# Graph network with mixture layers: storing counted blocks in the order they are made, and copying them to their homes later

**Profiler page.** One profiled execution on the slowest core, in us unless ns is written; L12 is line 12 of the kernel. 1 busy time (PEld: TensorE's weight loads), 2 busy tenths in 40 slices (PEclk: granted clock), 3 DMA queues, 4 the chain that ended last, 5 costly groups with the idle time before them and its releaser, 6 DMA issues. The chain is left out here.

```text
span 5257.1 us, 79533 instructions
## 1 busy us (share of the span) xinstructions
PE 3681.3 (70%) x22692; PEld 2854.5 (54%) x22694; DVE 2398.2 (46%) x7724; ACT 1353.4 (26%) x3470; POOL 1730.1 (33%) x1822
## 2 busy tenths in 40 slices
PE   4410166665399998544466658879899877977998
PEld 2310044442288864322345547749788756856877
DVE  6930155555521120899445541244322354554672
ACT  0000255450022223344333323315322200000122
POOL 4777676661677730000477740000000000001010
PEclk6555577776589999555677768859899988988999
DMA  2000233331100013122333320017300023323310
GB/s 98 19 3 3 54 100 97 97 97 24 37 4 3 3 58 147 40 54 55 85 105 105 105 57 12 2 48 223 90 0 0 2 88 105 128 93 109 126 42 24
DMA packets 283683, 334.69 MB, mean 64 GB/s; under 512 B 221632, under 2 KB 231830, under 8 KB 281936
## 3 DMA queue, kind: packets, MB, share of 16 engines
q1 hardware_dynamic: 213840, 212.31, 12.9%
q0 software_dynamic: 69632, 119.86, 9.1%
HBM read 252.41 MB, written 79.59 MB: 63 GB/s over the span
## 5 line engine op out<-in xcount | busy, mean ns | idle before, releaser
L1027 POOL DMA_INDIRECT rows<-table,meta_src x440 | 416.2, 946 | 781.3 <-PEq L1096 647.6
L415 POOL DMA_INDIRECT slots_src<-meta_dst,row_src x440 | 431.5, 981 | 261.2 <-issue 133.8
L2175 PEld LDWEIGHTS ph<-yT,w 128*128 128x128 f32 x4048 | 488.4, 193 | 41.2 <-issue 32.1
L2175 PE MATMUL ph<-yT,w 128*128 (+1 forms) x4048 | 503.7, 278 | 7.4 <-ACTq L2206 4.4
L1027 POOL DMA_INDIRECT rows<-table,meta_dst x440 | 416.2, 946 | 190.7 <-issue 100.8
L2222 ACT ACTIVATE h<-ph,b 128x128 f32<-128x128 f32 x1000 | 285.9, 368 | 704.1 <-PE pm L2180 610.6
L415 POOL DMA_INDIRECT slots_dst<-pay,row_dst x416 | 402.3, 967 | 186.4 <-issue 126.5
L2253 DVE TENSOR_TENSOR hm<-h,pm 128x512 f32<-128x512 f32 x200 | 137.4, 687 | 632.8 <-ACT h L2222 632.8
L1090 PE MATMUL pacc<-rows,oh 128*128 128x256 f32 x880 | 303.9, 499 | 174.0 <-DMA rows<-table,meta_src 155.0
L1560 PE MATMUL po<-parts,block 128*128 128x256 f16 (+1 forms) x3750 | 418.6, 273 | 1.1 <-DVEq L1639 1.1
L2195 PE MATMUL po<-w,hm 128*128 128x256 f32 x1600 | 398.8, 392 | 0.6 <-DVE hm L2253 0.6
(11 more groups left out here) (430 smaller groups left out, 5846.8 us busy)
## 6 DMA issues: line engine op xcount, KB each, us to landing
block<-cells_src SPq DMA_DIRECT2D x75, 800.0 KB, 4.4
block<-cells_dst SPq DMA_DIRECT2D x50, 800.0 KB, 4.3
table<-row SPq DMA_DIRECT2D x25, 896.0 KB, 3.6
cells_src<-stage SPq DMA_DIRECT2D x652, 32.0 KB, 1.5
cells_dst<-turned SPq DMA_DIRECT2D x25, 800.0 KB, 5.4
w<-in_f_w SPq DMA_DIRECT2D x4, 2048.0 KB
rows<-table,meta_dst POOLq DMA_INDIRECT x440
slots_src<-meta_dst,row_src POOLq DMA_INDIRECT x440, 2.1
```

The lines of the kernel that those rows point to most:

```text
L415: pool.indirect_dma_start(out=S.slots, out_offset=bass.IndirectOffsetOnAxis(ap=S.row[:, c:c + 1], axis=0), in_=pay[:, c, :], in_offset=Non ...
L1027: pool.indirect_dma_start(out=rows[:, slot, :], out_offset=None, in_=table, in_offset=bass.IndirectOffsetOnAxis(ap=idx[:, n, field:field + ...
L2175: mm = pe.matmul(ph[g % 2][:, j, :], w1[:, c, n * P:(n + 1) * P], k.yT[:, c, ds(t * P, P)], start=(c == 0), stop=(c == KC - 1))
```

**Starting point.**

| what | before |
|---|---|
| time, median of 3 runs (lowest to highest) | 5257.61 us (5257.57 to 5259.25) |
| the profiled execution's own time | 5258.89 us |
| its span | 5257.1 us |
| first and last store of the counting stage start at | 2135.6 and 2539.0 us |
| first typed gather starts at | 2542.93 us |
| VectorE busy, 2234 to 2366 us (inside the counting stage) | 118.92 of 132 us |
| GpSimd busy, 2628 to 2891 us (inside the typed gathers) | 199.02 of 263 us |
| DMA engines' mean busy share, 2366 to 2541 us and 2628 to 2891 us | 0.26 and 0.37 |
| granted TensorE clock, the same two stretches | 0.50 and 0.76 |

**Task.**

```python
def _L2_gnn_ref(x, edge_index, W, b):
    h = jnp.einsum('nd,od->no', x, W) + b
    row, col = (edge_index[0], edge_index[1])
    msgs = h[col]
    out = jax.ops.segment_sum(msgs, row, num_segments=h.shape[0])
    return out
...
    # second layer: sums of gathered rows by (node, edge type), divided by their count
    index = row * N_EDGE_TYPE + edge_type
    gathered = x[col]
    sums = jax.ops.segment_sum(gathered, index, num_segments=num_segments)
```

**Change tried.** The counting stage no longer looks up homes. SyncE stores each group of four blocks with one DMA, in the order in which they are made, to a new DRAM tensor `segments`. A new program, `bring_home`, runs on SyncE beside the typed gathers: it reads the home of each block and starts one DMA of 32 KB from `segments` to `cells_src` for each, 652 in all, and waits for them at the end of that stage.

```diff
@@ count_cells, scalar
-            wait(act, stored[g % STAGES], g // STAGES * 64)
+            wait(act, stored[g % STAGES], g // STAGES * 16)
@@ count_cells, sync
         for g in range(GROUPS):
-            if g % 2 == 0:
-                m = min(2, GROUPS - g)
-                home = loaded(k, mybir.EngineType.SP, T.home[0:1, 4 * g:4 * (g + m)], 0, BLOCKS - 1)
             sp.wait_ge(free, BANKS + g + 1)
-            for j in range(4):
-                sp.dma_start(cells[:, ds(home[g % 2 * 4 + j], 1), :],
-                             stage[:, g % STAGES, j * P:(j + 1) * P].unsqueeze(1)).then_inc(stored[g % STAGES], 16)
+            sp.dma_start(cells[:, 4 * g:4 * g + 4, :],
+                         stage[:, g % STAGES, :].rearrange("p (j q) -> p j q", j=4)).then_inc(stored[g % STAGES], 16)
         for i in range(STAGES):
-            sp.wait_ge(stored[i], 64 * len(range(i, GROUPS, STAGES)))
+            sp.wait_ge(stored[i], 16 * len(range(i, GROUPS, STAGES)))
+def bring_home(k, T, segments, cells):
+    SETS = 4
+    moved = [k.dma_sem(f"cells_moved{i}") for i in range(SETS)]
+
+    def sync(sp):
+        for s in range(0, BLOCKS, LOT):
+            home = loaded(k, mybir.EngineType.SP, T.home[0:1, s:min(s + LOT, BLOCKS)], 0, BLOCKS - 1)
+            for j in range(len(home)):
+                sp.dma_start(cells[:, ds(home[j], 1), :], segments[:, s + j:s + j + 1, :]).then_inc(moved[(s + j) % SETS], 16)
+        for i in range(SETS):
+            sp.wait_ge(moved[i], 16 * len(range(i, BLOCKS, SETS)))
+    return {"sync": sync}
@@ typed_aggregate
-        run(k, {"gpsimd": gpsimd, "tensor": tensor, "scalar": scalar, "vector": vector})
+        run(k, {"gpsimd": gpsimd, "tensor": tensor, "scalar": scalar, "vector": vector}, beside)
@@ build
+        segments = k.dram("segments", [P, BLOCKS, P], F16)
...
-                span.phase(count_cells(k, c, T, keys, locals_, by_src_cells))
+                span.phase(count_cells(k, c, T, keys, locals_, segments))
...
-            typed_aggregate(k, meta_s, bt_s, table7.rearrange("n (t d) -> (n t) d", t=NTYPE), inv, acc)
+            typed_aggregate(k, meta_s, bt_s, table7.rearrange("n (t d) -> (n t) d", t=NTYPE), inv, acc,
+                            bring_home(k, T, segments, by_src_cells))
```

More of the change, by code:

```diff
@@ L1029, in gather_rows, with typed_aggregate @@
             in_offset=bass.IndirectOffsetOnAxis(ap=idx[:, n, field:field + 1], axis=0)).then_inc(got[slot // half], 16)
-def typed_aggregate(k, meta, btile, table, inv, acc):
+def typed_aggregate(k, meta, btile, table, inv, acc, beside):
     nc = k.nc
```

**Outcome.** Faster: a run takes 0.88% less time than it did.

| | before | after |
|---|---|---|
| time, median | 5258.34 us (5257.57 to 5259.25, 4 runs) | 5212.06 us (5211.62 to 5212.62, 4 runs) |
| ratio, 95% interval | | 0.9912 (0.9895 to 0.9929) |
| the profiled execution's span | 5257.1 us | 5210.2 us |
| last store of the counting stage starts | 2539.0 us | 2490.8 us |
| first typed gather starts | 2542.93 us | 2494.94 us |

The kernel is 46.3 us faster, within the range given. The first typed gather starts 48.0 us earlier, and all else up to the end takes 1.1 us more (span less start of the first gather: 2714.2 before, 2715.3 after).

A forecast was written before the change was run, and what follows sets the result against it. SyncE's stores and VectorE's masks were taken to pace counting, GpSimd the typed gathers. The first gather starting 43 us earlier, about 40 us with VectorE idle time, and copies hidden beside the gathers, gave 5217 us, between 5203 and 5248 us.

The forecast's parts named there:

- the range given: Whole kernel: 5217 us predicted, between 5203 and 5248 us; faster by over 0.2% at 0.84.
- SyncE's rate was the brake: Counting stage: SyncE starts 652 stores at 0.62 us each with the reading of homes, 2.47 us per group of four.
- the gain comes in two parts, at the masks and at the end: Counting stage: stores cost little while masks are made, most at the end; VectorE ends up to 25 us earlier.
- The size: First typed gather: moves from 2542.93 to about 2500 us, 43 us, or about 40 us with some VectorE idle time.
- some 3 us of VectorE idle time for table reads: Counting stage: some VectorE idle time left for table reads, lowering the gain from 43 to about 40 us.
- nine groups left to evict: End of counting stage: some nine groups close after the last matmul, 1.42 us each, about 13 us.
- The price of a copy: Typed gather stage: 652 copies on SyncE at 0.62 us each take 403 us.
- 145 us: Typed gather stage: the copies end some 145 us before the gathers, which take 550 us.
- 0.84 us: Typed gather stage: a copy could take 0.84 us without showing, as GpSimd paces at 1.25 us per gather.
- The way to a slower kernel, copies that crowd the gathers: Typed gathers: DRAM-to-DRAM copies crowd their transfers, 57 us more, about 5273 us; slower given 0.09.
- 0.13 us: Typed gathers: assumed lengthening of each of 440 gathers by crowding copies, 57 us in all.

**Why the prediction was right, and what it sized wrongly.**

The main cause: before, SyncE was the slowest engine of the counting stage. It started 652 stores and read their homes in 403.4 us (2135.6 to 2539.0 us), 2.47 us per group of four blocks, while VectorE's masks need 2.14 us (348.3 us / 163 groups). The change took SyncE's time under the masks', and the next stage began 48.0 us earlier; the median fell by 46.3 us, from 5258.34 to 5212.06 us.

- **That SyncE's rate was the brake** held. With four stores per group kept, but in order and so without the lookup of homes, VectorE idled 0.1 us and the time was 0.9922 of before, next to 0.9912 for the whole change. So leaving out the lookups alone takes SyncE under the masks' pace, to 1.94 us per group. Eight staging buffers in place of four, with all stores and lookups kept, gave 0.9999: deeper buffering let the last mask come 10.0 us earlier, but the last store still started at 2537.5 us. Whether one store per group would be enough with the lookups kept was not measured, since the run meant for it read no homes in that stage; by an estimate from 0.52 us per read of eight homes and 0.32 us per store it would.
- **That the gain comes in two parts, at the masks and at the end** held, but their weights did not: it was said that the stores cost most at the end. VectorE's 25.1 us of idle time became 0.1 us, and the masks took 26.5 us less. The way from the last mask to the next stage's first gather fell by 22.1 us, from 39.1 to 17.0 us, since seven groups were left to evict after the last mask and not 13, and ScalarE no longer waited for stores between them.
- **The size was 5 us short**: the predicted 5217 us allowed some 3 us of VectorE idle time for table reads, had the masks end near 2480 us with nine groups left to evict, and put the first gather at about 2500 us. VectorE idled 0.1 us, the masks ended at 2477.97 us, and seven groups were left, evicted from 2479.56 to 2489.50 us: the first gather started at 2494.94 us. The nine was one too many as a reading too: the kernel before has eight evictions after its last matmul, and 13 after its last mask.
- **The price of a copy was mis-sized**: it was taken as 0.62 us, like a store with its home read. Measured, it is 0.76 us: the start alone holds SyncE for 498 ns, against 332 ns for the store before. So the copies took 495.4 us and not 403 us, and the last one started 54 us before the last gather, where 145 us had been forecast. It cost the gathers nothing because 0.84 us would still have fitted.
- **The way to a slower kernel, copies that crowd the gathers**, didn't happen; the 0.13 us by which it was to lengthen each gather came from no measured row. Between the first and the last of 440 gathers lie 549.6 us with the copies, 549.0 us in the kernel before and 548.9 us with the copies left out, at 0.57, 0.37 and 0.36 DMA share. GpSimd, at 1.25 us per gather, stays the pace. With the copies left out the kernel took 5204.18 us, where the changed kernel, run again on the same chip, took 5208.84 us; whether the copies cost those 4.7 us somewhere behind the gathers is open.

The Trainium skill, page "DMA: Bandwidth & Descriptors", section "Rules for kernel authors", says to coalesce many small transfers, since under 64 KB one pays mostly overhead. The traces agree on the overhead: a store of 128 KB took 319 ns to start and 1.7 us to land, one of 32 KB 332 ns and 1.5 us. But once the lookups are gone, four stores in one account for no more than the 5 us by which the way from the last mask to the first gather is shorter (17.0 against 22.1 us).

**What to carry to other kernels.**

When an engine that only starts transfers never waits for the engine that feeds it (here 2 waits in 652 starts), its own instruction time is the pace of the stage; more buffers behind it move the waiting about and not the end. Look for a later stage in which that queue is empty and another engine is the pace, and check that the moved work fits into it at its new price, not at its old one. For two engines close in pace (2.47 and 2.14 us per group), the gain ends where the second one takes over: leaving out the lookups alone already got there, and fewer stores added only 5 us at the end. And an experiment that puts work back should be read in its trace first: a read whose value nothing uses was not in the program that ran.

**What the runs showed of the hardware that was not expected.**

- A start of a 32 KB copy from DRAM to DRAM held SyncE for 498 ns (median), one of a 32 KB store from on-chip memory with a home read at run time 332 ns, and one of a 128 KB store to a fixed place 319 ns.
- A read of eight homes from the table into SyncE held it for 522 ns (median of 82), so the reads make up some 43 us of the 403.4 us. Without the lookups SyncE needed 85 us less for the same 652 stores (316 us where it was 401 us, both less its waits); what the rest of a lookup consists of was not separated.
- Four 32 KB stores to fixed places, started one behind another, had a median of 432 ns and up to 2017 ns. With homes read at run time in between the median was 332 ns, though 0.62 us passed per store. What holds the closer starts back was not tried.
- The mean length of one mask in the trace differed from run to run (243 to 293 ns in six traces), while its distance to the next was 0.16 us in each. Sums of busy time of overlapping instructions can't be compared between runs.
